# Queries of the first attention layer turned by a DMA transpose instead of TensorE

## The chip, the cores and the metric

The kernel runs on 1 core of one Trainium2 chip. The metric is the device time of one execution, in microseconds. Three runs of the kernel before took 1588.85, 1589.85 and 1589.87 us (median 1589.85). Engines are named as the profile names them: PE (TensorE), ACT (ScalarE), DVE (VectorE), POOL (GpSimd) and SP (SyncE, which only issues DMAs here).

## The reference, cut to what matters

Four layers with residuals act on x of shape 2 x 1024 x 256: two attention layers, then two mixture-of-experts layers, which the change does not touch. For the attention layers (16 heads of 64, one key and value shared by all heads, a null key and value from the condition):

```
layer 0:  q = l2norm(xn @ Wq) * q_scale ; k likewise ; sim = 8 q.k + bias(i - j)     # bias from a small network
layer 1:  q = (xn @ Wq) * 64**-0.5      ; k plain    ; sim = q.k + attn_bias[h, i, j] # bias read from memory
both:     causal mask, key mask, softmax, attn @ v, out @ Wout, layer norm, x = x + ...
```

The bias of layer 0 depends on i - j alone. The kernel computes it as a table of 16 x 1152 numbers in four parts, stores each part to memory and reads the rows of a tile back with shifted addresses.

## The kernel before

Each attention layer goes through 8 row tiles of 128 queries; tile t needs t + 1 blocks of 128 keys. A tile has 8 units (4 groups of 4 heads, for 2 batch entries), a unit has 4 heads, and each head is one step `n` of a software pipeline of 512 steps. All engines run the same loop over `n` (`m, k = divmod(n, 4)`), each executes its own list in order, and semaphores order them. "Layer 0" below is tiles 0 to 7 (units 0 to 63), "layer 1" tiles 8 to 15 (units 64 to 127); `U0` is 64.

Of one head, in order: PE multiplies queries and keys (L1741, L1742), DVE adds the bias and takes the row maximum (L1327, three instructions of lead), ACT takes the exponential (L899), PE transposes it (L1881), ACT rounds it to fp16 (`p_hi`, L1006), DVE subtracts for the low half (`p_lo`, L1431), PE multiplies with the values (L1525 to L1527). On DVE the bias add of head h of a unit is the first large instruction of a step, so the stretch from the bias add of one head to that of the next is one step on DVE: head 1 to head 2 is the step k = 3, head 2 to head 3 is the step k = 0.

The queries are kept as two fp16 halves. `q_a` holds the high half in partitions 0 to 63 and the low half in 64 to 127; `q_b` holds the high half again in 0 to 63 and a constant below. Both have two buffers, by unit.

In layer 0, for unit u:
- Step 4u - 11 (k = 1): PE projects (6 matmuls into the PSUM bank `aux`), ACT squares (L929) and copies to `q_n` in fp32 (L932), DVE sums the squares (L1457).
- Step 4u - 10 (k = 2): POOL takes the inverse root (L678, L679) and scales `q_n` in place (L682).
- Step 4u - 5 (k = 3): PE transposes `q_n` in two pieces of 128 x 128 fp32 (L1768) into `aux`, ACT copies both pieces to `q_b` (L920, two instructions), DVE subtracts twice for the low half in `q_a` (L1365), and POOL copies the high half from `q_b` to `q_a` (`query_copy`, L625).
- Step 4u - 3: PE begins the scores of the unit.

In layer 1 there is no normalisation. In step 4u - 11 ACT writes the high half (L938) and DVE the low half (L1358) to `q_16`, which lies in the memory of `q_n`, and SP issues one DMA transpose of 128 x 512 fp16 (`turn_queries`, L431) straight into `q_a`. That issue waits for the low half and until the scores of unit u - 2 no longer need the buffer. POOL copies the high half from `q_a` to `q_b` (L622) in step 4u - 5. `queries_by_dma(u)` chooses between the two ways.

SP issues in one fixed order. For each bias group g (two units): the store of a table part when one is due (`write_table`, g = 4, 8, 12; it waits for the part), `turn_queries(2g - 2)`, `turn_queries(2g - 1)` with transposes of the outputs between (in tiles 12 to 15 only), `load_bias(g)` (waits until both units that used that bias buffer are done), and sometimes a weight load (`load_job`, L412, which waits for POOL to have split an earlier weight).

POOL's list in the step k = 3 after the query copy is `denom` (L708), which DVE's reciprocal of the next step needs, and `o_null` (L711). In the start-up (negative n) ACT also splits the output weights (`out_half`, L839 and L842, two calls at n = -8), whose low halves POOL makes (L592).

Of the kernel before, what the change touches and what calls it, by code (L numbers as in the profile page):

```python
# [21 lines left out]
F16 = mybir.dt.float16  # L22
I32 = mybir.dt.int32
U8 = mybir.dt.uint8
ALU = mybir.AluOpType
# [68 lines left out]
def model(nc, a, out):  # L94
# [3 lines left out]
    with ctx:  # L98
        def sb(name, shape, dt=F32):
            return ctx.enter_context(nc.sbuf_tensor(name, shape, dt))  # L100
# [21 lines left out]
        v_s = [sb(f"v_s{i}", [P, B * TILES, 2, DH], F16) for i in range(2)]  # L122
        q_a = sb("q_a", [P, 2, HU * P], F16)
        q_b = sb("q_b", [P, 2, HU * P], F16)
        q_n = sb("q_n", [P, 2, UW])
        q_16 = q_n[:, :, :].bitcast(F16).rearrange("p a (h e d) -> p a h e d", h=HU, e=2)
        q_sq = sb("q_sq", [P, HU, DH])
        q_ss = sb("q_ss", [P, HU])
        q_r2 = sb("q_r", [P, 2, HU])
# [119 lines left out]

        def queries_by_dma(u):  # L250

            return u >= U0

        def query_turns(u):

# [141 lines left out]
        def load_at(jn):  # L397

            return 4 * (jn - 3) + 1 + (TILES * HG // 2 if jn >= 6 else 0)
# [98 lines left out]
        def _(sp):  # L498
# [23 lines left out]
            write_table(sp, 0)  # L522
            load_bias(sp, 0)
            load_bias(sp, 1)
            n_jobs = 3
            for g in range(2, STEPS * HG):
                if g % HG == 0 and g <= 3 * HG:
                    write_table(sp, g // HG)
                turn_queries(sp, 2 * g - 2)
                turn_outputs(sp, 2 * g - 5)  # L530
                turn_queries(sp, 2 * g - 1)
                turn_outputs(sp, 2 * g - 4)
                load_bias(sp, g)
                if n_jobs < 10 and g == load_at(n_jobs) + 1:
                    load_job(sp, n_jobs)
                    n_jobs += 1
            load_job(sp, n_jobs)
# [14 lines left out]
        def _(pool):  # L552
# [81 lines left out]
            for n in range(FIRST, LAST):  # L634
# [37 lines left out]
                if k == 2 and 0 <= m + 3 < U0:  # L672

                    u = m + 3
                    pool.wait_ge(s["q_ss"], u + 1)
                    if u >= 1:
                        pool.wait_ge(s["q_nd"], u)
                    link(gp.tensor_tensor(q_r2[:, u % 2, :], q_ss[:, :], mhalf[:, 0:HU], ALU.pow))  # L678
                    link(gp.tensor_scalar(q_r2[:, u % 2, :], q_r2[:, u % 2, :], 1e12 / WS, 1.0, ALU.min, ALU.mult))  # L679
                    pool.wait_ge(s["q_na"], u + 1)  # L680
                    q_h = q_n[:, u % 2, :].rearrange("p (h d) -> p h d", h=HU)
                    gp.tensor_tensor(q_h, q_h, q_r2[:, u % 2, :].unsqueeze(2).to_broadcast([P, HU, DH]), ALU.mult)\  # L682
                        .then_inc(s["q_nd"], 1)
                g, at_g = divmod(n + 4, 2 * HU)
# [105 lines left out]
        def _(act):  # L790
# [80 lines left out]
            for n in range(FIRST, LAST):  # L871
# [10 lines left out]
                    table_tanh2(0, sc[0][:, 0:512])  # L882
                if n == -8:
                    out_half(0)
                    out_half(1)
                first, second = banks(n)
                i = n + 1
# [26 lines left out]
                if k == 3 and 0 <= m + 2 < NU and not queries_by_dma(m + 2):  # L914
                    u = m + 2
                    act.wait_ge(s["q_t"], u + 1)
                    if u >= 2:
                        act.wait_ge(s["scores"], HU * (u - 1))
                    for e in range(2):
                        ac.activation(heads(q_b[0:DH, u % 2, :], e),  # L920
                                      first[e * DH:(e + 1) * DH, 0:UW].rearrange("p (c q) -> p c q", q=P), ACT.Copy)\
                            .then_inc(s["q_hi"], 1)
                if k == 1 and 0 <= m + 3 < NU:
                    u = m + 3
                    act.wait_ge(s["q_proj"], u + 1)
                    if u < U0:
                        if u >= 1:
                            act.wait_ge(s["q_ss"], u)
                        ac.activation(q_sq[:, :, :].rearrange("p h d -> p (h d)"), first[:, 0:UW], ACT.Square)\  # L929
                            .then_inc(s["q_sq"], 1)  # L930
                    if u < U0:
                        ac.activation(q_n[:, u % 2, :], first[:, 0:UW], ACT.Copy).then_inc(s["q_na"], 1)  # L932
                    else:
                        if query_turns(u - 2) > 0:
                            act.wait_ge(s_queries[u % 2], 16 * pair_turns(u - 2))
                        else:
                            act.wait_ge(s["q_t"], u - 1)
                        ac.activation(q_16[:, u % 2, :, 0, :], first[:, 0:UW].rearrange("p (h d) -> p h d", h=HU),  # L938
                                      ACT.Copy, scale=DH ** -0.5 / WS).then_inc(s["q_high"], 1)
# [97 lines left out]
        def _(dve):  # L1037
# [240 lines left out]
            for n in range(FIRST, LAST):  # L1278
# [76 lines left out]
                if k == 1 and U0 <= m + 3 < NU:  # L1355
                    u = m + 3
                    dve.wait_ge(s["q_high"], query_turns(u))
                    ve.scalar_tensor_tensor(q_16[:, u % 2, :, 1, :], first[:, 0:UW].rearrange("p (h d) -> p h d", h=HU),  # L1358
                                            DH ** -0.5 / WS, q_16[:, u % 2, :, 0, :], ALU.mult, ALU.subtract)\
                        .then_inc(s["q_low"], 1)  # L1360
                if k == 3 and 0 <= m + 2 < NU and not queries_by_dma(m + 2):
                    u = m + 2
                    dve.wait_ge(s["q_hi"], 2 * (u + 1))
# [562 lines left out]
```

## Time and profile before

| what | value |
|---|---|
| median of 3 runs | 1589.85 us |
| the profiled execution | 1590.79 us, of which the span from first to last instruction is 1589.0 us |
| busy share of the span | PE 89%, DVE 85%, ACT 70%, POOL 57% |
| mean granted TensorE clock | 0.986 |
| attention of layer 0 (first bias add of unit 0 to that of unit 64) | 40.7 to 690.8 us |
| attention of layer 1 (to about its last head) | 690.8 to 1245.0 us |

All times are from one execution with its trace, in microseconds from the start of the span unless marked ns. An idle time has behind it what ended it: `[0.92 <-DVE o_raw L1303]`. In the view of busy time by stretch, each row gives the length of a stretch and the busy time of each engine in it; its last line sums all stretches asked for.

### The profile page before, as it was taken

Reading aid. Unit: us, or ns where it says so; the run is one execution under the profiler, and the core shown is the slowest. Engines: PE = TensorE matmul, PEld = TensorE weight load, DVE = VectorE, ACT = ScalarE, POOL = GpSimd, SP = SyncE. Lnnn points to the kernel's source line nnn. Section 1 sums busy time; section 2 is a strip of 40 time slices with the busy share of each in tenths; the row PEclk is TensorE's granted clock in tenths of the full one; section 3 lists DMA queues with packets and bytes.
Section 4 is the critical chain, followed back from the end, with each engine's and each line's share of the span. In section 5 each row is a group of like instructions: output and inputs, shape, how many; then the busy total and the mean of one; then the engine's idle time right before and its main releaser. Section 6 shows DMA issues by size and latency. Waiting matters only on the chain. (4 is left out here: it accounts for less than half of the span.)

```text
span 1589.0 us, 45236 instructions
## 1 busy us (share of the span) xinstructions
PE 1416.8 (89%) x15572; PEld 1063.1 (67%) x15572; DVE 1357.6 (85%) x3565; ACT 1117.0 (70%) x2933; POOL 902.1 (57%) x1766
## 2 busy tenths in 40 slices
PE   4777878888999999977789999999999899999998
PEld 2556656666777777765667777777778566666665
DVE  6667888999999999976788998989899888888887
ACT  4566778887989998866778888888888533333332
POOL 6766778775656556577776454535343466622222
PEclk9899999999999999999999999999999999999999
DMA  5001211122211232223333234444443100000000
GB/s 161 18 29 55 83 52 55 61 68 74 81 63 73 95 107 82 65 55 58 94 98 98 78 95 106 130 97 112 124 129 103 38 27 21 1 1 1 14 14 27
DMA packets 102177, 109.08 MB, mean 69 GB/s; under 512 B 55146, under 2 KB 78784, under 8 KB 101952
## 3 DMA queue, kind: packets, MB, share of 16 engines
q1 hardware_dynamic: 100644, 105.52, 23.4%
q8 instruction: 128, 2.10, 0.6%
q10 hardware_dynamic: 1308, 0.67, 0.3%
q14 instruction: 97, 0.79, 0.2%
HBM read 91.41 MB, written 2.17 MB: 59 GB/s over the span
## 5 line engine op out<-in xcount | busy, mean ns | idle before, releaser
L1431 DVE TENSOR_TENSOR p_lo<-tp,p_hi 128x256 f16<-128x256 f32 (+3 forms) x896 | 422.2, 495 | 94.6 <-ACT p_hi L1006 88.4
L1881 PE MATMUL tp<-ident,probs 128*128 128x128 f32 x2304 | 416.8, 281 | 14.4 <-DVE p_lo L1431 12.2
L1006 ACT ACTIVATE p_hi<-tp 128x256 f16<-128x256 f32 (+3 forms) x896 | 389.8, 445 | 46.6 <-PE tp L1881 28.5
L899 ACT ACTIVATE probs<-biased,neg_max 128x256 f32<-128x256 f32 (+7 forms) x512 | 395.5, 773 | 14.4 <-DVE neg_max L1327 12.1
L1741 PE MATMUL sc<-k_a,q_a 128*128 128x512 f16 (+3 forms) x768 | 254.1, 331 | 76.3 <-DVE neg_max L1327 59.3
L1525 PE MATMUL op<-v_s,p_hi 128*128 128x64 f16 x2304 | 297.2, 194 | 18.4 <-DVE o_raw L1303 9.2
L1881 PEld LDWEIGHTS tp<-ident,probs 128*128 128x128 f32 x2304 | 263.0, 141 | 57.1 <-DVE p_lo L1431 42.7
L1527 PE MATMUL op<-v_s,p_lo 128*128 128x64 f16 x2304 | 296.8, 193 | 0.0
L1526 PE MATMUL op<-v_s,p_hi 128*128 128x64 f16 x2304 | 296.8, 193 | 0.0
L1525 PEld LDWEIGHTS op<-v_s,p_hi 128*128 128x128 f16 x2304 | 219.8, 99 | 36.7 <-DVE o_raw L1303 21.0
L1742 PE MATMUL sc<-k_b,q_b 128*128 128x512 f16 (+3 forms) x768 | 241.4, 328 | 0.0
L1526 PEld LDWEIGHTS op<-v_s,p_hi 128*128 128x128 f16 x2304 | 211.2, 98 | 9.5
L1527 PEld LDWEIGHTS op<-v_s,p_lo 128*128 128x128 f16 x2304 | 211.5, 98 | 0.0
L1327 DVE CUSTOM_DVE_ANT_0 biased<-sc,bias,neg_null 128x128 f32<-128x128 f32 (+7 forms) x256 | 205.8, 804 | 4.9 <-PE sc L1742 3.6
L1327 DVE CUSTOM_DVE_ANT_0 biased<-sc,bias,null_t 128x128 f32<-128x128 f32 (+7 forms) x256 | 205.8, 804 | 1.0
L615 POOL TENSOR_TENSOR p_lo<-probs,p_hi 128x512 f16<-128x512 f32 x80 | 92.5, 1156 | 176.6 <-ACT p_hi L869 176.6
L1741 PEld LDWEIGHTS sc<-k_a,q_a 128*128 128x128 f16 x768 | 74.9, 98 | 140.8 <-DVE neg_max L1327 86.4
L664 POOL TENSOR_TENSOR o_n<-o_raw,r_den 128x256 f32<-128x256 f32 x128 | 78.5, 613 | 140.4 <-DVE o_raw L1303 139.8
L869 ACT ACTIVATE p_hi<-probs 128x512 f16<-128x512 f32 x80 | 50.4, 630 | 130.5 <-DVE probs L1209 130.5
L863 ACT ACTIVATE biased<-sc 128x512 f32<-128x512 f32 x80 | 47.7, 596 | 91.1 <-PE sc L1527 91.1
L1197 DVE SCALAR_TENSOR_TENSOR x<-tp,comb,x 128x256 f32<-128x256 f32 x256 | 105.6, 474 | 0.0
L899 ACT ACTIVATION_READ_ACCUMULATOR probs<-biased,neg_max 128x1 f32 x512 | 99.8, 195 | 0.0
(359 smaller groups left out, 3479.3 us busy)
## 6 DMA issues: line engine op xcount, KB each, us to landing
bias<-rel_table SPq DMA_DIRECT2D x4, 2048.0 KB, 9.5
bias<-in_fside_16xSxS SPq DMA_DIRECT2D x4, 2048.0 KB, 9.0
bias<-rel_table SPq DMA_DIRECT2D x4, 1792.0 KB, 7.3
bias<-in_fside_16xSxS SPq DMA_DIRECT2D x4, 1792.0 KB, 8.8
bias<-rel_table SPq DMA_DIRECT2D x4, 1536.0 KB, 6.1
bias<-in_fside_16xSxS SPq DMA_DIRECT2D x4, 1536.0 KB, 7.6
bias<-rel_table SPq DMA_DIRECT2D x4, 1280.0 KB, 5.8
bias<-in_fside_16xSxS SPq DMA_DIRECT2D x4, 1280.0 KB, 6.8
```

The lines of the kernel that those rows point to most:

```text
L615: gp.tensor_tensor(h_lo[:, en % 4, :], h_f[:, en % 2, :], h_hi[:, en % 4, :], ALU.subtract)\
L899: ac.activation(probs[:, i % 2, 0:w], biased[:, i % 2, 0:w], ACT.Exp, bias=neg_max[:, u % 2, i % HU:i % HU + 1], scale=-1.0, accum_out=row ...
L1006: ac.activation(p_hi[:, gi % 4, 0:nb * P], tp[gi % 2][:, 0:nb * P], ACT.Copy)\
L1197: ve.scalar_tensor_tensor(x_t, tp[i // 2][:, (i % 2) * D:(i % 2 + 1) * D], weight, x_t, ALU.mult, ALU.add).then_inc(f["y"], 1)
L1327: ve.tensor_tensor_reduce(out=biased[:, i % 2, 0:w], in0=sc[i % 2][:, 0:w], in1=bias[:, g % 2, i % HU, 0:w], scale=-1.0, scalar=null_of(u) ...
L1431: ve.tensor_tensor(p_lo[:, gi % 4, 0:nb * P], tp[gi % 2][:, 0:nb * P], p_hi[:, gi % 4, 0:nb * P], ALU.subtract).then_inc(s["p_lo"], 1)
L1525: te.matmul(out_, l_hi, r_hi, start=first, stop=False)
L1526: te.matmul(out_, l_hi, r_lo, start=False, stop=False)
L1527: return te.matmul(out_, l_lo, r_hi, start=False, stop=last)
L1741: te.matmul(o_, q_a[:, u % 2, cols], k_a[layer][:, bt, c0:c0 + cw], start=True, stop=False)
L1742: last = te.matmul(o_, q_b[:, u % 2, cols], k_b[layer][:, bt, c0:c0 + cw], start=False, stop=True)
L1881: last = te.transpose(tp[gi % 2][:, jj * P:(jj + 1) * P], probs[:, n % 2, (j0 + jj) * P:(j0 + jj + 1) * P], ident[:, :])
```

## The change

`queries_by_dma` is true for every unit. In layer 0 the projection, the squares and the scaling on POOL stay where they are. New are, in step 4u - 8 (k = 0), one ACT copy of the scaled `q_n` to the high half in `q_16` (it waits for POOL's scaling and for the transpose of unit u - 2) and one DVE subtraction `q_n` - high for the low half, followed by the DMA transpose on SP. The PE transposes, two ACT copies and two DVE subtractions of step 4u - 5 go; POOL copies from `q_a` to `q_b` there, after the DMA. `q_n` has one buffer instead of two, so ACT's copy into it waits for DVE's subtraction of the unit before; `q_16` has memory of its own. On SP the first two query transposes stand behind the first bias loads, the stores of the table's parts stand behind the query transposes of their group, and one weight load (the output weights of layer 1) is issued three groups later. The second call of `out_half` moves from n = -8 to n = -6.

```diff
-        q_n = sb("q_n", [P, 2, UW])
-        q_16 = q_n[:, :, :].bitcast(F16).rearrange("p a (h e d) -> p a h e d", h=HU, e=2)
+        q_n = sb("q_n", [P, 1, UW])
+        q_16 = sb("q_16", [P, 2, HU, 2, DH], F16)
...
         def queries_by_dma(u):
-            return u >= U0
+            return u >= 0
...
             load_bias(sp, 1)
+            turn_queries(sp, 0)
+            turn_queries(sp, 1)
             n_jobs = 3
             for g in range(2, STEPS * HG):
-                if g % HG == 0 and g <= 3 * HG:
-                    write_table(sp, g // HG)
                 turn_queries(sp, 2 * g - 2)
                 turn_outputs(sp, 2 * g - 5)
                 turn_queries(sp, 2 * g - 1)
                 turn_outputs(sp, 2 * g - 4)
+                if g % HG == 0 and g <= 3 * HG:
+                    write_table(sp, g // HG)
                 load_bias(sp, g)
-                if n_jobs < 10 and g == load_at(n_jobs) + 1:
+                if n_jobs < 10 and g == load_at(n_jobs) + (4 if n_jobs == 5 else 1):
                     load_job(sp, n_jobs)
...
                 if n == -8:
                     out_half(0)
+                if n == -6:
                     out_half(1)
...
+                if k == 0 and 0 <= m + 2 < U0:
+                    u = m + 2
+                    act.wait_ge(s["q_nd"], u + 1)
+                    if u >= 2:
+                        act.wait_ge(s_queries[u % 2], 16 * pair_turns(u - 2))
+                    ac.activation(q_16[:, u % 2, :, 0, :], q_n[:, 0, :].rearrange("p (h d) -> p h d", h=HU),
+                                  ACT.Copy).then_inc(s["q_high"], 1)
...
-                        ac.activation(q_n[:, u % 2, :], first[:, 0:UW], ACT.Copy).then_inc(s["q_na"], 1)
+                        if u >= 1:
+                            act.wait_ge(s["q_low"], u)
+                        ac.activation(q_n[:, 0, :], first[:, 0:UW], ACT.Copy).then_inc(s["q_na"], 1)
...
+                if k == 0 and 0 <= m + 2 < U0:
+                    u = m + 2
+                    dve.wait_ge(s["q_high"], query_turns(u))
+                    ve.tensor_tensor(q_16[:, u % 2, :, 1, :], q_n[:, 0, :].rearrange("p (h d) -> p h d", h=HU),
+                                     q_16[:, u % 2, :, 0, :], ALU.subtract).then_inc(s["q_low"], 1)
```

## Rows read from the trace of the kernel before

**Rows 1.** By stretch, layers 0, 1: PE, PEld, DVE, ACT, POOL busy, clock, DMA share.

```profile
40.70:690.80 650.10, 564.59 (x6800) 443.97 (x6799) 566.90 (x1505) 533.92 (x1486) 429.48 (x913) 0.99 0.20 65
690.80:1245.00 554.20, 502.27 (x6403) 401.15 (x6400) 479.92 (x1299) 453.49 (x1218) 301.16 (x614) 0.99 0.39 99
```

**Rows 2.** Sums, 32 stretches head 1 to 2: tiles 0-3, 8-11, 4-7, 12-15.

```profile
sum 77.66, PE 55.77 PEld 40.29 DVE 66.74 ACT 56.63 POOL 67.67; mean PE 1.74 PEld 1.26 DVE 2.09 ACT 1.77 POOL 2.11
...
sum 34.56, PE 24.44 PEld 16.89 DVE 33.67 ACT 26.26 POOL 16.46; mean PE 0.76 PEld 0.53 DVE 1.05 ACT 0.82 POOL 0.51
...
sum 101.69, PE 94.37 PEld 73.20 DVE 97.72 ACT 89.98 POOL 63.66; mean PE 2.95 PEld 2.29 DVE 3.05 ACT 2.81 POOL 1.99
...
sum 68.22, PE 66.61 PEld 52.76 DVE 67.64 ACT 62.00 POOL 14.04; mean PE 2.08 PEld 1.65 DVE 2.11 ACT 1.94 POOL 0.44
```

**Rows 3.** The same sums, head 2 to head 3: tiles 0-3, 8-11, 4-7, 12-15.

```profile
sum 75.18, PE 66.13 PEld 49.27 DVE 54.34 ACT 50.82 POOL 51.08; mean PE 2.07 PEld 1.54 DVE 1.70 ACT 1.59 POOL 1.60
...
sum 80.32, PE 74.53 PEld 60.43 DVE 49.71 ACT 57.87 POOL 59.25; mean PE 2.33 PEld 1.89 DVE 1.55 ACT 1.81 POOL 1.85
...
sum 85.11, PE 82.58 PEld 66.02 DVE 83.08 ACT 75.19 POOL 36.98; mean PE 2.58 PEld 2.06 DVE 2.60 ACT 2.35 POOL 1.16
...
sum 101.47, PE 100.07 PEld 84.08 DVE 83.93 ACT 89.04 POOL 51.00; mean PE 3.13 PEld 2.63 DVE 2.62 ACT 2.78 POOL 1.59
```

**Rows 4.** By tile, q_b and q_n: ns min/median/max of the operations that go.

```profile
L920 ACT ACTIVATE q_b<-aux x128: 359/380/387, 35.3 to 669.7; 64x256 f16<-64x256 f32 x128
L1365 DVE TENSOR_TENSOR q_a<-aux,q_b x128: 417/423/429, 36.1 to 670.7; 64x256 f16<-64x256 f32 x128
...
L1768 PE MATMUL aux<-ident,q_n x128: 272/273/421, 34.9 to 668.8; 128*128 128x128 f32 x128
```

**Rows 5.** Timeline of PE, tile 6: the two query transposes and their successor.

```profile
498.93 0.38 PE L1768 MATMUL aux<-ident,q_n 128*128 128x128 f32 x2
499.15 0.49 PE L1881 MATMUL tp<-ident,probs 128*128 128x128 f32 x3
```

**Rows 6.** By line: the nearest operations to the new ACT copy and DVE subtraction.

```profile
L869 ACT ACTIVATE p_hi<-probs x80: 629/630/632, 1257.3 to 1581.4; 128x512 f16<-128x512 f32 x80
...
L1251 DVE TENSOR_TENSOR moe_w<-stage,null_k x8: 414/424/546, 340.5 to 380.9; 128x256 f32<-128x256 f32 x8
...
L1477 DVE SCALAR_TENSOR_TENSOR k_d<-k_d,k_r,k_scale x16: 272/277/724, 29.5 to 569.9; 128x64 f32<-128x64 f32 x16
```

**Rows 7.** By line and tile, DMA transposes of layer 1: issue, waiters, landing.

```profile
L431 SPq DMA_TRANSPOSE q_a<-q_n x64: 1189/1191/4740, 671.6 to 1218.2; - x64
...
  POOL q_b L622: 2.1, 3
...
DMA to landing us min/median/max: 2.4/2.6/8.5
```

**Rows 8.** Timeline of POOL and ACT, units 11 (tile 1) and 50 (tile 6).

```profile
117.00 0.61 POOL L682 TENSOR_TENSOR q_n<-q_n,q_r 128x256 f32<-128x256 f32 x1
...
118.40 0.36 ACT L913 ACTIVATE y_s<-sc 128x256 f32<-128x256 f32 x1
...
125.82 0.60 POOL L625 COPY q_a<-q_b 64x512 f16<-64x512 f16 x1
...
502.03 0.38 ACT L913 ACTIVATE y_s<-aux 128x256 f32<-128x256 f32 x1
...
511.51 0.60 POOL L625 COPY q_a<-q_b 64x512 f16<-64x512 f16 x1
```

**Rows 9.** Waits of the DMA queue of SP: the stores of the table.

```profile
SPq L440 <- DVE moe_w L1130: 58.0, 3, 19.8
```

**Rows 10.** Timeline of SP and POOL in the start-up.

```profile
33.71 0.93 SPq L456 DMA_DIRECT2D bias<-rel_table  x2
...
39.29 0.60 POOL L625 COPY q_a<-q_b 64x512 f16<-64x512 f16 x1
```

More of the change, by code:

```diff
@@ L680, in _ @@
                     pool.wait_ge(s["q_na"], u + 1)
-                    q_h = q_n[:, u % 2, :].rearrange("p (h d) -> p h d", h=HU)
+                    q_h = q_n[:, 0, :].rearrange("p (h d) -> p h d", h=HU)
                     gp.tensor_tensor(q_h, q_h, q_r2[:, u % 2, :].unsqueeze(2).to_broadcast([P, HU, DH]), ALU.mult)\
```

## The prediction

> **What bounds the kernel now.** I read the busy time by stretch first, then the same view step by step, then single operations, the timeline around two units, and the queue's waits.
>
> Both attention layers do the same scores, exponentials, transposes and products with the values, over the same tile widths. Yet layer 0 takes 650.1 us and layer 1 554.2 [rows 1]. In layer 0 DVE is busy 566.9 of 650.1 (87%), PE 564.6 (87%), ACT 533.9 (82%), POOL 429.5 (66%). No engine is full: each step is a chain that goes PE, ACT, DVE and back, and an instruction put on any of the three delays the other two unless there is idle time just there.
>
> Step by step the difference has a place. From the bias add of head 1 to that of head 2 (step k = 3, where queries are transposed) layer 0 spends 77.66 us in tiles 0 to 3, where layer 1 spends 34.56 over the same 32 steps; in tiles 4 to 7 it is 101.69 against 68.22 [rows 2]. The next step (k = 0) shows the other sign: 75.18 against 80.32 and 85.11 against 101.47 [rows 3]. PE is busy 93% (74.53 of 80.32) and 99% (100.07 of 101.47) of that step in layer 1, 88% and 97% in layer 0: what PE is not held up by in one step it meets as its own work in the next.
>
> **The change part by part.** The sum is made against the profiled execution, 1590.79 us (span 1589.0 and 1.8 around it), which is 0.9 above the median shown.
>
> *Removed, 64 times:* two ACT copies (2 x 0.380), two DVE subtractions (2 x 0.423) [rows 4] and two PE transposes. One PE transpose lasts 0.273 [rows 4], but they are pipelined: the next matmul starts 0.22 after the first of the pair [rows 5], so I count 0.22. One behind the other this is a chain of 0.22 + 0.76 + 0.85 = 1.83 us in step k = 3. The step is longer than layer 1's by (77.66 - 34.56) / 32 = 1.35 us in tiles 0 to 3 and by (101.69 - 68.22) / 32 = 1.05 in tiles 4 to 7 [rows 2]. With the chain gone step k = 3 holds nothing that layer 1's does not hold, and I let it fall to layer 1's length: -43.1 - 33.5 = -76.6 us. Bound from the other side: DVE's own two instructions alone, 64 x 0.846 = -54 us.
>
> *What comes late next:* PE's work in step k = 0. There I let the length rise to layer 1's: + 5.1 + 16.4 = +21.5 us [rows 3]. The bounds are 0 (PE finds its time in the old gaps) and these 21.5.
>
> *Added in step k = 0, 64 times:* one ACT copy of 128 x 256 from SBUF and one DVE subtraction of that size. Nearest rows: an ACT copy of 256 columns takes 0.380 [rows 4], one of 512 columns out of SBUF 0.630 [rows 6]; I take 0.4. On DVE the same size with both inputs in SBUF took 0.414 to 0.546, median 0.424 [rows 6]; I take 0.42. ACT's rounding of the probabilities stands behind the copy and DVE's next subtraction waits for that rounding, so the two additions run mostly side by side, and the path pays the larger one: 64 x 0.42 = +26.9. Bounds: 0, where DVE waits anyway (in tiles 0 to 3 it is idle 75.18 - 54.34 = 20.8 us of this step [rows 3]), and 64 x 0.82 = 52 if one follows the other.
>
> Together -76.6 + 21.5 + 26.9 = -28.2 us. As a check by engine: DVE loses 64 x (0.846 - 0.424) = 27 us of work, ACT 64 x (0.76 - 0.4) = 23, PE 14; with DVE and PE at 87% a saving between 14 and 27 plus some shorter waits is what one would expect.
>
> On that subtraction the traces show something more. A small DVE operation with two SBUF inputs (L1477) takes 0.272 at best and 0.724 at worst, though the median is 0.277; the eight of the new one's size had one at 0.546 [rows 6]. The subtractions that go read one input from PSUM and stay between 0.417 and 0.429 [rows 4]. The Trainium skill (page "SBUF — State Buffer", section "Who interferes with whom") says that a DVE instruction with two SBUF inputs contends with a GpSimd instruction that reads SBUF, and that whoever comes second waits for the whole instruction. The spread of L1477 agrees with this; the medians say that here it seldom hits. What it would do if it always hit is a rival below.
>
> *New waits.* (1) ACT's new copy waits for POOL's scaling; behind it on ACT stands the rounding of the step's probabilities, and DVE and PE wait for that. In unit 11 POOL's scaling ends at 117.61 and ACT is done with what stands ahead of the new copy at 118.76: 1.15 us to spare [rows 8]. The step between the two shortens by 1.35 in these tiles, so a wait of 0.2 can appear: 0 to 32 x 0.2 = 6.4 us. I take 0, because that instruction of ACT itself follows POOL's earlier work. (2) POOL's query copy waits for the DMA; behind it on POOL stands `denom`, which DVE's reciprocal needs. A transpose lands 2.6 us after its issue (median) and 8.5 at worst, and in layer 1, at the same places of the loop, POOL waited three times, 2.1 us in all [rows 7]. In unit 11 the issue would come at 118.76 + 0.4 + 0.42 = 119.6 and POOL's copy stands at 125.82: 6.2 us, 4.9 after the shortening. In unit 50 it is 502.41 + 0.82 = 503.2 to 511.51: 8.3, or 7.2 after it [rows 8]. Cost 0. (3) ACT's copy into the single `q_n` waits for a DVE subtraction one step earlier in the lists; the bias add that ACT's exponential ahead of it needs belongs to that same DVE step. Cost 0; were it late, PE's bank `aux` would stay taken and the next projections with it.
>
> *Moved.* Each transpose holds SP for 1.19 us [rows 7], two per bias group of 2 x 650.1 / 64 = 20.3 us; the bias load behind them has most of that time. The stores of the table parts waited 58.0 us in three waits [rows 9] with the query transposes now to be behind them; set behind the transposes of their group they wait less, and the load that follows waits for the same two units anyway: 0. The weight load three groups later is still 12 steps ahead of POOL's first use of it: 0. The second `out_half` call leaves ACT free for the second unit's projection a little earlier: 0.
>
> *Start-up.* SP is free at 33.71 + 0.93 = 34.64; a transpose then lands at 37.2 (2.6 later) to 43.1 (8.5 later). POOL reaches the first query copy at 39.29 after work of its own [rows 10]. So 0 to +3.9 us, once; I take 0.
>
> **The rivals.**
> 1. *The step k = 0 does not grow by PE's work:* -76.6 + 26.9 = -49.7, 1540 us. For it: 88% PE in that step leaves gaps. Against: layer 1 shows the growth.
> 2. *The scaling on POOL becomes the bound in the narrow tiles:* tiles 0 to 3 give nothing, since ACT waits at the new copy; what stays is tiles 4 to 7 with -33.5 + 16.4 + 13.4 = -3.7: 1586 us; half of the tiles held that way gives 1574. For it: 1.15 us to spare against 1.35. Against: POOL is busy only 66%.
> 3. *DVE's subtraction is always shut out by POOL:* each costs 0.724 - 0.272 = 0.45 more [rows 6], 64 x 0.45 = 29, which eats the gain: 1590 us. For it the worst rows, against it the medians.
> 4. *Slower: the transposes land late.* At the worst landing of layer 1, 8.5 us, POOL's copy would be 8.5 - 4.9 = 3.6 us late in tiles 0 to 3 and 8.5 - 7.2 = 1.3 in tiles 4 to 7: 32 x 4.9 = 157 us if all were. Already one in six of them (26 us) cancels the gain; one in three (52) gives 1589.85 - 28 + 52 = 1614. For it: the transposes share one queue with the bias loads, and up to 8.5 was seen. Against: layer 1, with the DMA engines busier (0.39 against 0.20 [rows 1]), lost 2.1 us.
>
> **How the numbers follow.** Forecast: 1589.85 - 28.2 = 1561.7, so 1562 us, with a chance of 0.55; its own range, from the bounds of the added pair and of PE's work, is 1550 to 1575. Rival 1 has 0.13, rival 2 0.14, rival 3 0.07, rival 4 0.11. Differences under 0.2% (3.2 us) cannot be told from none. Faster: 0.55 + 0.13 + 0.10 of rival 2 = 0.78. Within 0.2%: 0.04 of rival 2 and rival 3, 0.11. Slower: 0.11. A range of 1543 to 1590 leaves out the lower half of rival 1, rival 4 and a little of rival 3: 0.2.
>
> **What would show it.** Step k = 3 of layer 0 at about 35 us per 32 steps in tiles 0 to 3 and 68 in tiles 4 to 7; step k = 0 at about 94 and 115. No L1768, L920 or L1365; a DVE subtraction `q_16` near 0.42; transposes landing in 2.6, and POOL L622 waiting for DMA a few us in all. Layer 1 unchanged at 554. Wrong would be an ACT wait for POOL in front of the new copy in most units (rival 2), new subtractions near 0.8 (rival 3), POOL waiting at L622 for DMA in dozens of units (rival 4), or more stretches of PE at half its clock, now that it has less to do.

## The result, and the profile after

The changed kernel takes 1576.06 us (median of 4 runs, 1574.97 to 1578.77), the kernel before on the same chip 1589.86 (1588.85 to 1590.08): a ratio of 0.9917, 95% interval 0.9900 to 0.9934. It is faster by 13.8 us, just under half of the 28 that were forecast. The profiled execution of after took 1575.8 us, its span 1573.1.

The first view is the busy time by stretch of the kernel after, layers 0 and 1, with the columns of [rows 1].

```profile
40.59:676.67 636.08, 554.35 (x6673) 436.90 (x6672) 542.11 (x1442) 509.85 (x1422) 433.88 (x913) 0.97 0.28 80
676.67:1229.17 552.50, 500.14 (x6402) 399.54 (x6400) 479.19 (x1299) 453.40 (x1218) 301.11 (x613) 0.99 0.38 99
```

Layer 0 went from 650.1 to 636.1 [rows 1]; layer 1 and all that is not attention moved by under 2 us. Within layer 0 the gain lies in one half: tiles 0 to 3 went from 282.6 to 281.0 us (forecast: -24.6), tiles 4 to 7 from 367.5 to 355.1 (forecast: -3.7). Of the narrow tiles, 0 and 1 fell from 133.3 to 128.9, while 2 and 3, where POOL also splits weights, rose from 149.4 to 152.1. The sums over 32 stretches show it step by step. After, in this order: head 1 to 2 (k = 3), head 2 to 3 (k = 0) and head 3 to the next unit's head 0 (k = 1), each for tiles 0 to 3 and then for tiles 4 to 7.

```profile
sum 45.62, PE 34.30 PEld 24.61 DVE 38.25 ACT 23.96 POOL 39.53; mean PE 1.07 PEld 0.77 DVE 1.20 ACT 0.75 POOL 1.24
...
sum 69.88, PE 64.22 PEld 49.92 DVE 69.42 ACT 59.88 POOL 46.46; mean PE 2.01 PEld 1.56 DVE 2.17 ACT 1.87 POOL 1.45
...
sum 112.78, PE 94.28 PEld 69.93 DVE 67.50 ACT 78.00 POOL 83.62; mean PE 2.95 PEld 2.19 DVE 2.11 ACT 2.44 POOL 2.61
...
sum 113.31, PE 108.36 PEld 88.47 DVE 102.15 ACT 100.28 POOL 55.78; mean PE 3.39 PEld 2.76 DVE 3.19 ACT 3.13 POOL 1.74
...
sum 71.52, PE 59.63 PEld 47.69 DVE 54.19 ACT 55.47 POOL 40.37; mean PE 1.86 PEld 1.49 DVE 1.69 ACT 1.73 POOL 1.26
...
sum 99.01, PE 93.19 PEld 78.90 DVE 89.97 ACT 85.22 POOL 62.81; mean PE 2.91 PEld 2.47 DVE 2.81 ACT 2.66 POOL 1.96
```

The last two of these steps before, which no group shows:

```profile
sum 80.13, PE 63.74 PEld 50.63 DVE 54.64 ACT 61.54 POOL 44.35; mean PE 1.99 PEld 1.58 DVE 1.71 ACT 1.92 POOL 1.39
...
sum 108.10, PE 102.20 PEld 86.72 DVE 91.03 ACT 91.29 POOL 63.44; mean PE 3.19 PEld 2.71 DVE 2.84 ACT 2.85 POOL 1.98
```

Against [rows 2, 3]:

| step | tiles 0-3, forecast | measured | tiles 4-7, forecast | measured |
|---|---|---|---|---|
| k = 3 (head 1 to 2) | -43.1 | -32.0 | -33.5 | -31.8 |
| k = 0 (head 2 to 3) | +18.5 | +37.6 | +29.8 | +28.2 |
| k = 1 (head 3 to 0) | 0 | -8.6 | 0 | -9.1 |
| k = 2 (head 0 to 1) | 0 | +1.4 | 0 | +0.2 |

The large miss is step k = 0 of the narrow tiles, which grew by 19 us more than forecast. The work of POOL in it rose from 51.08 [rows 3] to 83.62, while its work in step k = 3 fell from 67.67 [rows 2] to 39.53: POOL does about the same work per unit (118.8 us in the two steps before, 123.2 after) and now falls behind the others into the next step.

The added operations, by tile `q_n` (ns min/median/max), and what the operations on this tile waited for (us, times): the subtraction for the new copy, ACT's next copy into `q_n` for the subtraction, the new copy for POOL's scaling.

```profile
L931 ACT ACTIVATE q<-q_n x64: 399/408/417, 32.0 to 645.4; 128x256 f16<-128x256 f32 x64
L1376 DVE TENSOR_TENSOR q<-q_n,q x64: 409/430/997, 33.6 to 645.8; 128x256 f16<-128x256 f32 x64
...
  ACT q L931: 50.5, 49
  DVE q L1376: 5.2, 4
  POOL q_n L684: 2.5, 2
```

The transposes (L431), who waited for them (us, times), and their landing:

```profile
L431 SPq DMA_TRANSPOSE q_a<-q x128: 1189/1191/5341, 34.5 to 1202.6; - x128
...
  POOL q_b L624: 3.3, 2
...
DMA to landing us min/median/max: 2.4/2.4/9.8
```

The waits in tiles 0 to 3 (us in all, times, longest), after and then before:

```profile
DVE q L1376 <- ACT q L931: 38.8, 28, 2.4
...
ACT p_null L1027 <- POOL d_null L702: 24.8, 24, 2.3
...
DVE p_lo L1448 <- ACT p_hi L1018: 9.0, 19, 1.3
```

```profile
DVE p_lo L1431 <- ACT p_hi L1006: 30.0, 39, 2.9
...
ACT p_null L1015 <- POOL d_null L700: 12.3, 14, 1.8
```

DVE's wait for ACT has changed its place, from the probabilities to the new subtraction; ACT's own wait for POOL has doubled. One unit of tile 2 shows how they hang together: the timelines of POOL, ACT and DVE (start, length, idle before).

```profile
186.61 0.61 POOL L666 TENSOR_TENSOR o_n<-o_raw,r_den 128x256 f32<-128x256 f32 x1
...
188.40 0.37 POOL L604 TENSOR_SCALAR stage<-stage,g_in 128x128 f32<-128x128 f32 x1
...
190.10 1.02 POOL L680 TENSOR_TENSOR q_r<-q_ss,mhalf 128x4 f32<-128x4 f32 x1
191.21 0.24 POOL L681 TENSOR_SCALAR q_r<-q_r 128x4 f32<-128x4 f32 x1
191.53 0.61 POOL L684 TENSOR_TENSOR q_n<-q_n,q_r 128x256 f32<-128x256 f32 x1
192.10 0.20 POOL L702 TENSOR_TENSOR d_null<-neg_max,neg_null 128x4 f32<-128x4 f32 x1
```

```profile
192.34 0.21 ACT L1027 ACTIVATE p_null<-d_null 128x4 f32<-128x4 f32 x1 [1.29 <-POOL d_null L702]
192.45 0.60 ACT L902 ACTIVATE probs<-biased,neg_max 128x384 f32<-128x384 f32 x1
...
193.05 0.36 ACT L916 ACTIVATE y_acc<-sc 128x256 f32<-128x256 f32 x1
193.31 0.41 ACT L931 ACTIVATE q<-q_n 128x256 f16<-128x256 f32 x1
```

```profile
193.75 0.42 DVE L1376 TENSOR_TENSOR q<-q_n,q 128x256 f16<-128x256 f32 x1 [1.84 <-ACT q L931]
```

POOL works from 186.6 to 192.3 with one wait of 0.19 us, for DVE. `d_null`, 0.20 us, is the last of that list; ACT's `p_null` waits 1.29 for it, and behind `p_null` in ACT's list stand the exponential of a head that was ready, the copy of the outputs, and the new copy, for which DVE waits 1.84.

### The profile page after: what moved, and what is told of

The parts are those of the page before. It is cut to its first block and busy times, and to the rows that moved or that the text cites. A ratio compares the mean times of both kernels' runs of the same rounds, so it can differ in the third digit from the quotient of the medians.

```text
span 1573.1 us, 44904 instructions
## 1 busy us (share of the span) xinstructions
PE 1406.5 (89%) x15444; PEld 1056.4 (67%) x15444; DVE 1333.2 (85%) x3501; ACT 1092.9 (69%) x2869; POOL 906.2 (58%) x1766
## 5 line engine op out<-in xcount | busy, mean ns | idle before, releaser
L1758 PEld LDWEIGHTS sc<-k_a,q_a 128*128 128x128 f16 x768 | 75.1, 98 | 143.4 <-DVE neg_max L1339 93.7
L902 ACT ACTIVATION_READ_ACCUMULATOR probs<-biased,neg_max 128x1 f32 x512 | 99.3, 194 | 0.0
```

Of the source, the lines that this page charges most:

```text
L902: ac.activation(probs[:, i % 2, 0:w], biased[:, i % 2, 0:w], ACT.Exp, bias=neg_max[:, u % 2, i % HU:i % HU + 1], scale=-1.0, accum_out=row ...
L1758: te.matmul(o_, q_a[:, u % 2, cols], k_a[layer][:, bt, c0:c0 + cw], start=True, stop=False)
```

## The experiments

Three theories of the gain that is missing in tiles 0 to 3. **A**: POOL's list ahead of `d_null` holds ACT's `p_null`, and so the loop through all engines. **B**: the new copy and subtraction stand ahead of `p_hi` and `p_lo` in their lists and delay these. **C**: PE has less to do, falls to the lower of its two clock levels more often, and is slower. All ratios are to the kernel before; the changed kernel's own is 0.9917 (0.9900 to 0.9934). A time of tiles is that of one execution with its trace, and such times scatter: tiles 0 to 3 took 282.6 us in the kernel before, 281.1 in e4, where they run the same way, and 279.5 in e8, whose median is that of the kernel before. A difference of 3 to 4 us between two traces shows nothing by itself.

**e1, p_null behind the next exponential** (on ACT, one step later):

```diff
+                if k == 0 and 0 <= m - 1 < NU:
+                    u = m - 1
+                    act.wait_ge(s["d_null"], u + 1)
...
-                if k == 3 and 0 <= m < NU:
-                    u = m
-                    act.wait_ge(s["d_null"], u + 1)
```

> The changed kernel, but ACT's exponential of the null column (p_null), which waits for POOL's d_null, stands behind the exponential of the next head instead of ahead of it. Theory A (in tiles 0 to 3 the removed chain was replaced by ACT's wait for POOL, whose list is late): the 24.8 us of that wait in tiles 0 to 3 partly go, these tiles (281.0 us in the changed kernel) fall by 10 to 20 us, total 1556 to 1566. Theory B (the new ACT copy and DVE subtraction one behind the other are the cost): within 3 us of 1576. Theory C (stretches of PE at half its clock are the cost): within 3 us of 1576.

1588.4 us, 1.0000 (0.9989 to 1.0011). Tiles 0 to 3 took 282.6, layer 1 562.5 instead of 552.5. The expectation missed. ACT's wait at `p_null` in tiles 0 to 3 fell from 24.8 to 8.9 us, and these tiles did not get shorter. `denom` and `o_null` on POOL need `p_null` and DVE's `o_raw` needs these, so the move may lengthen another path, in layer 1 too: POOL's idle time ahead of `denom` whose end the profile doesn't explain grew from 99.3 to 179.9 us. It doesn't tell the theories apart.

**e2, weight pieces later.** POOL's splitting of weights, 1.7 us per unit in the timeline above, moved out of tiles 2 and 3. DVE's null columns, which hang on these weights, move with it from tile 4 to tile 6:

```diff
-                if n_jobs < 10 and g == load_at(n_jobs) + (4 if n_jobs == 5 else 1):
+                if n_jobs < 10 and g == load_at(n_jobs) + (12 if n_jobs == 5 else 1):
...
-                        and n >= max(2 * STEP_N, 2 * HU * load_at(pieces[split[0]][0])):
+                        and n >= max(4 * STEP_N, 2 * HU * load_at(pieces[split[0]][0])):
...
-                if 0 <= n - 132 <= 2 * KC * HG:
-                    null_step(n - 132)
+                if 0 <= n - 196 <= 2 * KC * HG:
+                    null_step(n - 196)
```

> The changed kernel, but POOL's splitting of the weights of layer 1 (18 pieces of about 1.6 us, one per unit, in tiles 2 to 4) starts two tiles later, in tiles 4 to 6, with the weight load and DVE's null columns that hang on it. Theory A: tiles 2 and 3 (152.1 us in the changed kernel) fall by 8 to 20 us, tiles 4 to 6 rise by less than 5, total 1558 to 1571. Theories B and C: tiles 2 and 3 unchanged within 3 us, total 1574 to 1580.

1577.22 us, 0.9934 (0.9922 to 0.9946). Tiles 2 and 3 fell from 152.1 to 143.1; tiles 5 and 6, where the work now stands, rose by 3.1 and 7.4, the latter with DVE's null columns in it. So A was right on the narrow tiles and wrong on the total (1558 to 1571 expected): this work of POOL costs time in tiles 2 and 3, and its new place was not free.

**e3, PE kept busy** with idle transposes in tiles 2 and 3 as well:

```diff
-                        if n < 2 * STEP_N:
+                        if n < 4 * STEP_N:
                             idle_turns(2, tp[gi % 2])
```

> The changed kernel, with the idle PE transposes that tiles 0 and 1 have in each step in tiles 2 and 3 as well. Theory C: the half-clock stretches in tiles 2 and 3 (17 us of them in the changed kernel, none before) go and these tiles fall by 5 to 12 us, total 1564 to 1571. Theories A and B: the stretches may go, but the time stays within 3 us of 1576 or rises by up to 5, since PE waits there.

1578.98 us, 0.9945 (0.9933 to 0.9957). Tiles 2 and 3 by stretch, after and then e3:

```profile
169.50:321.60 152.10, 127.18 (x1322) 91.85 (x1320) 120.79 (x386) 113.70 (x376) 116.58 (x247) 0.94 0.28 74
```

```profile
169.90:322.90 153.00, 137.98 (x1569) 112.95 (x1568) 122.73 (x386) 117.02 (x376) 117.16 (x248) 1.00 0.28 75
```

The granted clock rose from 0.94 to 1.00 and the stretch did not get shorter. C is out for tiles 2 and 3, unless the idle transposes, 10.8 us more of PE, cost what the clock gave back. Tiles 0 and 1, at 0.91 after and 0.94 before, were not tried.

**e4, DMA transposes from tile 4 on**, PE transposes before:

```diff
-            return u >= 0
+            return u >= U0 // 2
```

> Tiles 0 to 3 transpose the queries on PE as before, tiles 4 to 7 by DMA as in the changed kernel (the DMA's source lies in other unused memory). Theory A and what the trace shows: tiles 0 to 3 at the 282.7 us of before, tiles 4 to 7 at the 355 of the changed kernel, total 1574 to 1580, so that the narrow tiles gave nothing. If instead the gain hung on the whole layer (a theory of fewer half-clock stretches or of the start-up), tiles 4 to 7 would keep some of their 367.6 and the total would lie above 1582.

1576.12 us, 0.9930 (0.9917 to 0.9943). Tiles 0 to 3 took 281.1 the old way, tiles 4 to 7 355.1. The whole gain is that of tiles 4 to 7.

**e5, d_null ahead of the root and the scaling** on POOL (step k = 2):

```diff
+                if k == 2 and 0 <= m < NU:
+                    u = m
+                    pool.wait_ge(s["probs"], HU * (u + 1))
+                    gp.tensor_tensor(d_null[:, :], neg_max[:, u % 2, :], null_of(u), ALU.subtract)\
+                        .then_inc(s["d_null"], 1)
                 if k == 2 and 0 <= m + 3 < U0:
...
                     u = m
-                    pool.wait_ge(s["probs"], HU * (u + 1))
...
```

> The changed kernel, but POOL computes d_null (0.2 us, ready one step earlier) ahead of the scaling of the queries instead of behind it; nothing else of POOL's list, and nothing of ACT's, moves. Theory A (in the narrow tiles the loop DVE row result, POOL's list, d_null, ACT's null exponential, next exponential, copy, DVE subtraction is what sets a unit): ACT no longer waits for POOL at p_null (24.8 us in tiles 0 to 3 of the changed kernel), tiles 0 to 3 (281.0 us) fall by 8 to 20, ratio to the kernel before 0.980 to 0.987. Theory B (the wait is only where the loss shows; the added ACT copy and DVE subtraction are the loss): ACT waits at the new copy instead, total within 0.2% of the changed kernel, ratio 0.991 to 0.994.

1571.56 us, 0.9901 (0.9888 to 0.9915). Tiles 0 to 3 took 276.8, which is 4.2 less; the interval overlaps that of the changed kernel. ACT's wait at `p_null` is nearly gone (1.0 us), and DVE still waits for the new copy. So taking that wait away gives 4.2 us at most. e5's step k = 0 in tiles 0 to 3, then its waits there:

```profile
sum 106.13, PE 88.63 PEld 66.80 DVE 69.47 ACT 73.65 POOL 77.83; mean PE 2.77 PEld 2.09 DVE 2.17 ACT 2.30 POOL 2.43
```

```profile
DVE q L1378 <- ACT q L933: 29.8, 29, 2.2
...
ACT y_s L918 <- PE sc L1546: 11.9, 22, 1.8
```

**e8, the same edit in the kernel before:**

```diff
+                if k == 2 and 0 <= m < NU:
+                    u = m
+                    pool.wait_ge(s["probs"], HU * (u + 1))
...
```

> The kernel before with d_null ahead of the scaling. Theory A: the removed chain still holds the step k = 3, little to gain: 0 to 5 us (ratio 0.997 to 1.000). If POOL's list bound the narrow tiles already before the change: 5 to 12 us faster (ratio 0.992 to 0.997). Theory B: 0.

1587.38 us, 0.9996 (0.9986 to 1.0005): nothing. If the place of `d_null` matters at all, it does so only after the change.

**e6 and e7, 0.61 us more on POOL** behind the scaling and ahead of `d_null`, in 29 units (17.7 us), in the changed kernel and in the kernel before:

```diff
+                if k == 2 and 3 <= m + 3 < U0 // 2:
+                    gp.tensor_tensor(moe_w[:, 5536:5792].rearrange("p (a n) -> p a n", a=2),
+                                     ident[:, :].unsqueeze(1).to_broadcast([P, 2, P]),
+                                     ident[:, :].unsqueeze(1).to_broadcast([P, 2, P]), ALU.mult)
```

> The changed kernel with one more POOL operation of 128 x 256 (0.61 us, result unused) per unit in tiles 0 to 3, right behind the scaling and ahead of d_null: 29 of them, 18 us of POOL. Theory A: POOL's list is on the path of nearly every narrow unit, the time grows by 12 to 19 us (ratio 1.000 to 1.005). Theory B: POOL idles 54 us in these tiles, the time grows by less than 5 us (ratio below 0.996).

> The kernel before with the same additional POOL operation. Theory A: in the kernel before the query transposes, ACT copies and DVE subtractions cover a good part of POOL's list in step k = 3, so it costs half or less of what it costs in the changed kernel: 2 to 9 us (ratio 1.001 to 1.006). Theory B: as little as in the changed kernel, under 5 us. If it costs as much as in the changed kernel (12 us or more), POOL's list bound the narrow tiles already before the change, and the chain that was removed lay beside it.

After: 1589.93 us, 1.0015 (1.0006 to 1.0024); tiles 0 to 3 went from 281.0 to 293.3, 12.3 of the 17.7 added. Before: 1596.35 us, 1.0056 (1.0044 to 1.0069); 282.6 to 290.7, 8.1 of 17.7. The medians say the same: the ratio rose by 0.0098 after (15.6 us) and by 0.0056 before (8.9), so POOL's list up to `d_null` costs more after the change than before it. In e6 step k = 0 and the wait took it all up:

```profile
sum 125.79, PE 92.28 PEld 67.30 DVE 68.14 ACT 80.91 POOL 97.40; mean PE 2.88 PEld 2.10 DVE 2.13 ACT 2.53 POOL 3.04
```

```profile
ACT p_null L1031 <- POOL d_null L706: 38.9, 25, 2.8
```

**e9, POOL's query copy replaced by a DMA**, which removes POOL's work behind `d_null`:

```diff
+            eng.wait_ge(s_queries[u % 2], 16 * pair_turns(u))
+            eng.dma_start(q_b[0:DH, u % 2, :], q_a[0:DH, u % 2, :]).then_inc(s_dup[u % 2], 16)
...
-                        query_copy(u + 2)
```

> The changed kernel without POOL's query copy (0.60 us per unit): SP waits for the transpose and copies the high half from q_a to q_b by a plain DMA instead, in both layers. The opposite of adding to POOL's list. Theory A (POOL's list is in the loop of the narrow units, at about 0.7 to 0.9 of what is added or taken away): tiles 0 to 3 (281.0 us in the changed kernel) fall by 8 to 16 us, tiles 4 to 7 by 0 to 4, ratio to the kernel before 0.980 to 0.988. Theory B (the added ACT copy and DVE subtraction are the loss): within 4 us of the changed kernel, ratio 0.990 to 0.994. If the DMA copy lands too late, PE waits for it ahead of the scores and the time rises.

1579.81 us, 0.9941 (0.9929 to 0.9954), tiles 0 to 3 at 278.2 in its trace, which is of the fastest of its five executions (1574.94). A missed here, and has to be put more narrowly: POOL's work ahead of `d_null` counts, for its work behind there is no sign. There `denom` waits for `p_null` anyway (13.7 us, 32 times in e9). The run is not a clean opposite of e6, since SP now also waits until each transpose has landed (246.1 us in 128 waits) and PE waited three times for the new DMA (5.0 us).

**e10, the new copy behind `p_hi` and the subtraction behind `p_lo`:**

```diff
                     if j == 0:
+                        if k == 0 and 0 <= m + 2 < U0:
+                            u = m + 2
+                            act.wait_ge(s["q_nd"], u + 1)
...
+                        if k == 0 and 0 <= m + 2 < U0:
+                            u = m + 2
+                            dve.wait_ge(s["q_high"], query_turns(u))
...
```

> The changed kernel with the new ACT copy behind the first rounding of the probabilities of its step, and the DVE subtraction behind the first subtraction for p_lo, instead of ahead of them; POOL's list as it was. Theory B: the 0.4 us that each unit's rounding waited are given back, 32 x 0.3 to 0.4 in tiles 0 to 3 and as much in tiles 4 to 7, 10 to 25 us in all (ratio 0.977 to 0.987). Theory A: the unit's loop goes through POOL, to which this changes nothing: tiles 0 to 3 within 4 us of 281.0, total within 5 us (ratio 0.989 to 0.995).

1577.86 us, 0.9938 (0.9924 to 0.9952), tiles 0 to 3 at 280.7. DVE's wait went back to its old place and was as long as both had been (38.8 and 9.0):

```profile
DVE p_lo L1444 <- ACT p_hi L1011: 48.2, 45, 2.3
ACT p_null L1028 <- POOL d_null L702: 25.3, 25, 2.3
```

B is out as long as POOL's list is as it is: DVE waits for ACT whichever of the two comes first.

**e11, e5's edit and the weight pieces in the step k = 3** instead of k = 1:

```diff
-                if k == 1 and job_end[2] <= split[0] < job_end[9]\
+                if k == 3 and job_end[2] <= split[0] < job_end[9]\
```

> The changed kernel with d_null ahead of the scaling, and with POOL's weight pieces at the end of the step k = 3, ahead of its wait for DVE's row result, instead of between that result's scaling and the query's. No work is removed. Theory A: the pieces leave the loop, tiles 2 and 3 fall by another 6 to 9 us below the 147.4 us of the kernel with d_null first alone, and the 4 pieces of wide tiles give 1 to 2: ratio 0.983 to 0.987. Theory B: as with d_null first alone, 0.989 to 0.992.

1574.88 us, 0.9915 (0.9901 to 0.9928). Tiles 2 and 3 took 146.9, as in e5 (147.4), PE's output transposes now wait 7.7 us for POOL's `o_n` (3.6 in e5), and layer 1 was 4 us longer than in e5. The expectation missed; it looks as if the work only changed its victim.

**e12 to e14, no root.** POOL's inverse root is left out in units 3 to 31, 1.35 us per unit with its gaps (the queries of these units are scaled with an earlier unit's factors): in the changed kernel, in the kernel before, and with e5's edit.

```diff
-                    link(gp.tensor_tensor(q_r2[:, u % 2, :], q_ss[:, :], mhalf[:, 0:HU], ALU.pow))
+                    if not 3 <= u < U0 // 2:
+                        link(gp.tensor_tensor(q_r2[:, u % 2, :], q_ss[:, :], mhalf[:, 0:HU], ALU.pow))
...
```

> The changed kernel without POOL's inverse root in units 3 to 31 (the scaling then uses an earlier unit's factors; the queries of those units are scaled wrongly). The two instructions and their gaps are about 1.35 us of POOL ahead of the scaling and of d_null, 29 x 1.35 = 39 us in tiles 0 to 3. Theory A (in the narrow tiles the loop runs from DVE's o_raw through POOL's list up to d_null, then ACT's p_null and the next exponential, and back): tiles 0 to 3 fall from 281.0 us by 20 to 27, about to the 258 that was forecast, the whole to a ratio of 0.975 to 0.98 of the kernel before, and ACT's p_null no longer waits for POOL. Rival A' (the loop without POOL, from PE through ACT's copy and DVE's subtraction, is nearly as long): under 10 us, a ratio of 0.985 to 0.99.

> The kernel before, its root left out in the same units. Theory A says that POOL's list bounds it less, since its step with the query transposes was long: 0.45 of the 39 us, as the added operation cost it, 15 to 18 us at most, a ratio of 0.989 to 0.991. If less than 5 us come back, taking from POOL's list does not mirror adding to it, and the bound of before in the narrow tiles was the chain PE, ACT, DVE alone, as the forecast had it.

> The changed kernel with d_null ahead of the scaling on POOL and the root left out in units 3 to 31. Theory A: once d_null is early, what is left of POOL's list in the loop is the scaling ahead of ACT's copy, so both together give little more than the root alone: tiles 0 to 3 at 255 to 262 us, a ratio of 0.974 to 0.979. Rival A': as with d_null first alone, tiles 0 to 3 at 270 to 277, a ratio of 0.987 to 0.991.

e12: 1565.96 us, 0.9860 (0.9844 to 0.9877); tiles 0 to 3 fell by 11.4 to 269.6, between the two expectations and nearer to A', in whose range the ratio lies. e13: 1584.77, 0.9974 (0.9964 to 0.9985); 282.6 to 279.7, the smallest case expected. e14: 1567.66, 0.9867 (0.9854 to 0.9881); 272.5, no better than e12, as A had it, but at the level that A' gave. In e12 it is POOL that waits, in its list's first instruction, and DVE's wait for the copy is still there. Its step k = 0 in tiles 0 to 3, then the waits:

```profile
sum 102.92, PE 88.46 PEld 66.80 DVE 70.43 ACT 76.46 POOL 61.54; mean PE 2.76 PEld 2.09 DVE 2.20 ACT 2.39 POOL 1.92
```

```profile
POOL o_n L666 <- DVE o_raw L1316: 34.6, 25, 2.5
DVE q L1377 <- ACT q L932: 30.2, 29, 2.2
```

So POOL holds about half of the missing 23 us. For the other half a theory **S**: the pair of copy and subtraction stands in one line on the path, which the forecast had as the upper bound of that term.

**e15 and e16, a small pair.** Copy and subtraction of units 3 to 31 on 4 of 64 columns, in the changed kernel and in e12:

```diff
+                    w = 4 if 3 <= u < U0 // 2 else DH
...
-                                     q_16[:, u % 2, :, 0, :], ALU.subtract).then_inc(s["q_low"], 1)
+                                     q_16[:, u % 2, :, 0, 0:w], ALU.subtract).then_inc(s["q_low"], 1)
```

> The changed kernel with the new ACT copy and DVE subtraction of units 3 to 31 cut to 4 of 64 columns per head (the rest of those queries is left stale). The order, the waits and the transposes stay; what goes is the work of the pair, about 0.4 + 0.42 us less a floor of some 0.1 each, 0.6 us per unit or 18 us over 29 units one behind the other, 9 if the path pays only one of the two. Theory S (the pair stands in one line on the path, DVE waiting while ACT copies): tiles 0 to 3 fall by 12 to 18 us. Theory A alone (POOL's list ahead of d_null bounds these tiles and the pair lies beside it): they fall by under 6.

> The same together with POOL's inverse root left out in units 3 to 31, which alone gave 269.6 us in tiles 0 to 3. Theory S: once POOL's list is short the pair is all that is left of the gap to the forecast of 258, so tiles 0 to 3 fall to 252 to 260 us, a ratio of 0.975 to 0.98, and DVE's wait of 30 us at the subtraction for ACT shrinks to under 15. If they stay above 264, the rest of the gap lies in neither POOL's list nor the pair.

e15: 1574.99 us, 0.9915 (0.9901 to 0.9929). e16: 1560.28, 0.9825 (0.9809 to 0.9840). Tiles 0 to 3 in the traces of the four:

| us | whole pair | small pair | difference |
|---|---|---|---|
| with root | 281.0 | 277.7 | -3.3 |
| without root | 269.6 | 262.4 | -7.2 |
| difference | -11.4 | -15.3 | -18.6 both |

The small pair is far from gone. In units 3 to 31 the copy took 0.2 us instead of 0.41 in the mean, the subtraction 0.33 instead of 0.50 with the root and 0.39 instead of 0.61 without it. So 0.37 and 0.42 us per unit were cut. With the root 3.3 / 29 = 0.11 of it came back, which the medians don't show (0.9915 against 0.9917); without the root it was 7.2 / 29 = 0.25, and the ratios, 0.9860 and 0.9825, stand clear of each other. This fits two loops of nearly the same length, one through POOL, one through copy and subtraction, where shortening one exposes the other. e16 missed S's numbers by a little (262.4 where 252 to 260 stood), and DVE still waits 24.7 us at the subtraction where under 15 stood; `p_null`, the exponential and the outputs' copy stand ahead of the copy on ACT. Its step k = 0 is as long as the forecast had it, 75.2 + 18.5 = 93.7. That is luck and confirms no term: e16 has no root and a shorter pair, and the forecast had the whole of both.

```profile
sum 93.54, PE 84.12 PEld 65.64 DVE 65.26 ACT 66.23 POOL 59.43; mean PE 2.63 PEld 2.05 DVE 2.04 ACT 2.07 POOL 1.86
```

Of the versions that compute everything, e5 is the fastest: 1571.56 us beside 1587.94 of the kernel before on the same chip. Its interval overlaps that of the changed kernel, so that it is the faster of the two is not shown.

## Why the prediction was wrong where it was

**Step k = 3, -76.6 forecast, -63.8 measured.** The mechanism was right. In tiles 4 to 7 it is right in size: DVE is now busy 69.42 of 69.88, as in layer 1 [rows 2]. In tiles 0 to 3 the step stayed at 45.6, not 34.6, and at 44.5 to 47.2 in every variant with DMA transposes in these tiles. Here 11.1 us of the forecast failed, with the sentence "step k = 3 holds nothing that layer 1's does not hold". The forecast compared the lengths of two steps; the work that was left on DVE stood in the same rows: 66.74 - 32 x 0.846 = 39.7 us [rows 2, 4], 5 more than the whole forecast length. Measured are 38.25. What layer 1 does not have there is above all the small network of the bias table (L1100, L1120 and their statistics, 5.7 us of DVE in these 32 steps).

**Step k = 0, PE's growth and the added pair, +48.4 forecast, +65.8 measured.** In tiles 4 to 7 it came out (28.2 of 29.8); PE is busy 96% of it. In tiles 0 to 3 it was 37.6 where 18.5 stood, and this is the step that failed most: the value 0 for the new waits behind POOL. Wait (1) was put at the new copy, with 0 to 6.4 us. ACT waited there twice, 2.5 us. It waited at `p_null` instead, 24.8 us against 12.3 before: one instruction later in POOL's list, ahead of the exponential in ACT's.

Shown is that POOL's list up to `d_null` is in the loop of these tiles, and more so than before the change: added work came through to 70% after and to 46% before (e6, e7), and without the root the tiles gave back 11.4 us after and about 3 before (e12, e13). Of the 19.1 us that step k = 0 was longer than forecast, e12 takes back 9.9. That the list acts through the wait at `p_null` is not shown: e5 took this wait away, and 4.2 us at most came back, which one trace does not tell from scatter. The other half of the miss stays open. The pair has a part in it once the list is short (e16), but whether its term, 0.42 per unit, was too small can't be said, since no run took the whole pair out. That the kernel before had time for POOL's list because its step k = 3 was long, and that the removal of 1.83 us from the other engines' loop took that time away, is read from the sums, not tried.

**Head 3 to 0, nothing forecast, -17.7 measured.** The two steps that were forecast sum to +2.0 (-63.8 + 65.8); the gain of the change is this third one, which the forecast did not have. It is the step k = 1, in which PE projects the next queries into the bank `aux`. Before, PE's weight loads waited 11.5 us and its matmuls 4.7 over the whole run for that bank until DVE had subtracted the queries (L1365), all of it in this step; after, this wait does not exist. The waits of the whole run before:

```profile
PEld aux L1525 <- DVE q_a L1365: 11.5, 25, 1.3
...
PE aux L1525 <- DVE q_a L1365: 4.7, 11, 1.1
```

The gain goes with the change tile by tile: in e4 it is there in tiles 4 to 7 (98.9) and not in tiles 0 to 3 (78.9). That the bank is its cause was not tried by itself; what one step loses and the next gains also depends on where the lists fall behind each other.

**The rivals.** Rival 2 had the outcome of the narrow tiles (they gave next to nothing) and the right engine, but ACT hardly waited at the new copy; "POOL is busy only 66%" was no argument against it. Its total, 1586 us, missed because tiles 4 to 7 gave 12.5 us and not 3.7. Rival 3 came true in part. The median of 430 ns hides two groups: 37 subtractions took 409 to 454 ns, 27 took 555 to 997, and in tiles 4 to 7 these are 19 of 32. Each of the 27 began while a POOL instruction was running and ended 0.28 us after it. One of them, on POOL and on DVE:

```profile
483.52 0.73 POOL L747 TENSOR_TENSOR y_acc<-y_acc,y_s 128x256 f32<-128x256 f32 x1
```

```profile
483.78 0.75 DVE L1376 TENSOR_TENSOR q<-q_n,q 128x256 f16<-128x256 f32 x1 [0.30 <-ACT q L931]
```

The Trainium skill (page "SBUF — State Buffer", section "Who interferes with whom") lets a DVE instruction with two SBUF inputs wait for a whole one of GpSimd that reads SBUF; all 27 agree with that. Against 0.42 us each, DVE was busy 8.9 us longer on the 64. This is not the gain that is missing: tiles 4 to 7, with most of the long ones, came out as forecast in step k = 0, and in e10, where only 12 were long, these tiles took 356.6 us, not less.

Rival 4 is out: POOL waited for a transpose 3.3 us, twice, though one landed only after 9.8. The start-up cost nothing: the first bias add starts at 40.6 against 40.7. Of the moves on SP no cost is seen; none was tried by itself.

**The range.** 1550 to 1575 does not follow from the bounds that the forecast names. With 0 to 52 us for the pair and 0 to 21.5 for PE's work, its sum runs from -76.6 to -3.1, so from 1513 to 1587 us, and the measured 1576 lies inside.

What stays open: which of ACT's and DVE's operations hold the half of the narrow tiles' miss that POOL's list does not, and whether the 7.4 us of DVE's idle time in step k = 3 of tiles 0 to 3 (45.62 less 38.25, against 0.9 in layer 1) can be had back. No run aimed at the latter.

## What to carry to other kernels

When a step is to shrink to the length of a sibling, take from the same row the work that each engine keeps in it; the larger of the two is the floor. Ask of every engine off the path not how busy it is but how long its list is from its last wait to the instruction for which another engine waits, and how much of the time it had for that list the change takes away. Where two loops are nearly the same length, the price of an operation depends on which of them is the longer: it has to be measured with the other one shortened too. And look at the spread of a new instruction, not only at its median.

## What the runs showed of the hardware

TensorE's granted clock in tiles 2 and 3 was 0.94 after the change, with stretches at the lower of its two levels, and e3, at 1.00, was not shorter. A DMA transpose of 128 x 512 fp16 landed 2.4 us after its issue in the median even when 128 of them shared the queue with the bias loads; the issue took 1.19 us on SP and once 5.34. POOL's inverse root of 128 x 4 numbers took 1.02 us, more than the scaling of 128 x 256 behind it (0.61). A DVE subtraction with both inputs in SBUF that began during a POOL instruction with SBUF inputs ended 0.28 us after that instruction, 27 times of 64, and took up to 0.997 us; the subtractions that the change removed, with one input in PSUM, never took more than 0.429.
